# Context rows loaded as 112 and 13, and another order of VectorE's work in the shared expert and the routing

## What was changed

Each load of context rows is issued as two, of partitions 0 to 111 and 112 to 124; the load of the table of row numbers is split in the same way, at 96. In the shared expert VectorE makes its products as soon as each chunk is there: the choice of experts, the routing and the tables stand between them, TensorE's table products come one chunk later, and the quantisation of wq moves to the adding of the first half's results. The four scale rows of wp are spread by four products into one bank, in the second half's third result, and copied at once. In the second expert layer the choice for the first seven sequences is made during the last batch, and that of the eighth alone after it.

```diff
             def context(b):
                 if b >= Z:
                     sp.wait_ge(s.read_ps, b - Z + 1)
-                sp.dma_start(cx[:, b % Z, :, :], a["ctx"][b].rearrange("(p c) d -> p c d", p=MP)).then_inc(s.ctx_loaded[b % Z], 16)
+                rows = a["ctx"][b].rearrange("(p c) d -> p c d", p=MP)
+                for first, end in ((0, 112), (112, MP)):
+                    sp.dma_start(cx[first:end, b % Z, :, :], rows[first:end]).then_inc(s.ctx_loaded[b % Z], 16)
...
-                act.dma_start(idrow[:], idtab.rearrange("(t p) o -> t (p o)", p=P)).then_inc(s.idrow_loaded, 16)
+                rows = idtab.rearrange("(t p) o -> t (p o)", p=P)
+                for first, end in ((0, 96), (96, L0.NT)):
+                    act.dma_start(idrow[first:end, :], rows[first:end, :]).then_inc(s.idrow_loaded, 16)
...
-            weigh(L0)
-
             for h in range(2):
                 for n, (c, w) in enumerate(SCH):
                     act.wait_ge(s.gate_ps, len(SCH) * h + n + 1)
                     act.wait_ge(s.hs_ready, FREE + len(SCH) * h + n - 1)
                     act.activation(silg[0:w, n % 2, :], bank[2 * (n % 2)][0:w, 0:TH], ACT.Silu).then_inc(s.silg_ready, 1)
+                    if h == 0 and n == 1:
+                        weigh(L0)
...
-                    if g == 0 and h == 0 and n == 2:
+                    if g == 0 and h == 0 and n == 3:
...
-                pe.matmul(bank[6][0:S, 0:P], ones[:, 0:S], wdiag[:], start=True, stop=True).then_inc(s.swpb_ps, 1)
+                pe.matmul(bank[6][0:S, o * P:(o + 1) * P], ones[:, 0:S], wdiag[:, o, :], start=True, stop=True).then_inc(s.swpb_ps, 1)
...
-                    if h == 0 and n == 1:
+                    if h == 0 and n == 2:
                         tables(L0)
-                    if h == 0 and n == 3:
+                    if h == 0 and n == 4:
...
-                        spread_scale(0)
-            for o in range(1, DC):
-                spread_scale(o)
-            pe.wait_ge(s.wdiag_ready, DC + 1)
-            pe.wait_ge(s.shared_added, FREE + B)
+                        for o in range(DC):
+                            spread_scale(o)
             tiles(L0)
...
-            def route(L):
+            def choose(L, first, end):
 
                 K, E = L.K, L.E
-                for b in range(B):
+                n = end - first
+                for b in range(first, end):
                     last = dve.max(L.top[:, b, :], L.lg[:, b, :])
                 done(last)
-                dve.tensor_tensor(L.wexp[:], L.top[:], L.top[:, :, 0:1].broadcast_to([S, B, 8]), ALU.subtract).then_inc(routing.top_ready, 1)
-                for b in range(B):
+                last = dve.tensor_tensor(L.wexp[:, first:end, :], L.top[:, first:end, :],
+                                         L.top[:, first:end, 0:1].broadcast_to([S, n, 8]), ALU.subtract)
+                if end == B:
+                    last.then_inc(routing.top_ready, 1)
+                for b in range(first, end):
                     last = dve.max_index(L.topi[:, b, :], L.top[:, b, :], L.lg[:, b, :])
                 done(last)
-                done(dve.tensor_copy(L.eidx[:], L.topi[:]))
-                for b in range(B):
+
+            def mark_chosen(L, first, end):
+
+                K, E = L.K, L.E
+                done(dve.tensor_copy(L.eidx[:, first:end, :], L.topi[:, first:end, :]))
+                for b in range(first, end):
                     last = dve.tensor_tensor(L.onehot[:, b, :, :], iota64[0:S, 0:E].unsqueeze(1).broadcast_to([S, K, E]),
                                              L.eidx[:, b, 0:K].unsqueeze(2).broadcast_to([S, K, E]), ALU.is_equal)
                 done(last)
+
+            def route(L):
+
+                K, E = L.K, L.E
                 with nc.allow_low_precision("ones and zeros are exact in bf16"):
...
+                if not L.gated:
+                    shared_product(0, 4)
                 done(dve.tensor_reduce(L.rowk[:], L.prod, AX.X, ALU.add))
                 dve.memset(L.rowi[:, B * K:], 0)
                 dve.tensor_copy(L.rowi[:, 0:B * K], L.rowk[:].rearrange("p b k -> p (b k)")).then_inc(routing.rows_known, 1)
+                if not L.gated:
+                    further_experts(L)
...
-            route(L0)
...
-                dve.tensor_scalar(wdiag[:], ident[:], swp[:, o:o + 1], None, ALU.mult).then_inc(s.wdiag_ready, 1)
-
-            def take_scale(o):
-                dve.wait_ge(s.swpb_ps, o + 1)
-                return dve.tensor_copy(swpb[:, o * P:(o + 1) * P], bank[6][0:S, 0:P])
-
-            for h in range(2):
-                for n, (c0, w) in enumerate(SCH):
-                    dve.wait_ge(s.silg_ready, len(SCH) * h + n + 1)
-                    if n == 0:
-                        dve.wait_ge(s.shared_ps, FREE + (B // 2) * h)
-                    dve.tensor_tensor(hsT[0:w, n, :], silg[0:w, n % 2, :], bank[2 * (n % 2) + 1][0:w, 0:TH], ALU.mult).then_inc(s.hs_ready, 1)
-
-                    if h == 0 and 1 <= n <= 3:
-                        (tables, token_rows, further_experts)[n - 1](L0)
-                    if h == 1 and 2 <= n:
-                        copy_weights(0, n - 2)
-                    if n >= len(SCH) - DC:
-                        quantise_weights(h, n - len(SCH) + DC)
-                for t in range(B // 2):
-                    b = (B // 2) * h + t
-                    dve.wait_ge(s.shared_ps, FREE + b + 1)
-                    dve.tensor_tensor(x_all[:, b, :], bank[4 + t % 2][0:S, :], x_all[:, b, :], ALU.add).then_inc(s.shared_added, 1)
-                    if h == 1 and t < 2:
-                        copy_weights(1, 2 * t)
-                        copy_weights(1, 2 * t + 1)
-                    if h == 1 and t == 1:
-                        scale_diagonal(0)
-                    if h == 1 and t == 2:
-                        take_ids(L0)
-                        first_ids(L0)
-                        take_scale(0)
-                        scale_diagonal(1)
-                    if h == 1:
-
-                        dve.wait_ge(s.high_ready, t + 1)
-                        dve.tensor_tensor(wlo[:, t, :], wkvT[:, t, :], whi[:, t, :].bitcast(F32), ALU.subtract)
-            for o in range(1, DC):
-                last = take_scale(o)
-                if o + 1 < DC:
-                    scale_diagonal(o + 1)
-            last.then_inc(s.wdiag_ready, 1)
+                dve.tensor_scalar(wdiag[:, o, :], ident[:], swp[:, o:o + 1], None, ALU.mult).then_inc(s.wdiag_ready, 1)
+
+            def shared_product(h, n):
+                c0, w = SCH[n]
+                dve.wait_ge(s.silg_ready, len(SCH) * h + n + 1)
+                if n == 0:
+                    dve.wait_ge(s.shared_ps, FREE + (B // 2) * h)
+                dve.tensor_tensor(hsT[0:w, n, :], silg[0:w, n % 2, :], bank[2 * (n % 2) + 1][0:w, 0:TH], ALU.mult).then_inc(s.hs_ready, 1)
+
+            def shared_result(h, t):
+                b = (B // 2) * h + t
+                dve.wait_ge(s.shared_ps, FREE + b + 1)
+                dve.tensor_tensor(x_all[:, b, :], bank[4 + t % 2][0:S, :], x_all[:, b, :], ALU.add).then_inc(s.shared_added, 1)
+
+            def split_weights(t):
+
+                dve.wait_ge(s.high_ready, t + 1)
+                dve.tensor_tensor(wlo[:, t, :], wkvT[:, t, :], whi[:, t, :].bitcast(F32), ALU.subtract)
+
+            shared_product(0, 0)
+            choose(L0, 0, B)
+            mark_chosen(L0, 0, B)
+            shared_product(0, 1)
+            route(L0)
+            shared_product(0, 2)
+            tables(L0)
+            shared_product(0, 3)
+            token_rows(L0)
+            shared_product(0, 5)
+            for t in range(B // 2):
+                shared_result(0, t)
+                quantise_weights(0, t)
+
+            shared_product(1, 0)
+            shared_product(1, 1)
+            for n in range(2, len(SCH)):
+                shared_product(1, n)
+                copy_weights(0, n - 2)
+                quantise_weights(1, n - 2)
+            for o in range(DC):
+                scale_diagonal(o)
+            for t in range(B // 2):
+                shared_result(1, t)
+                if t < 2:
+                    copy_weights(1, 2 * t)
+                    copy_weights(1, 2 * t + 1)
+                if t < 2:
+                    split_weights(2 * t)
+                    split_weights(2 * t + 1)
+                if t == 2:
+                    take_ids(L0)
+                    first_ids(L0)
+                    dve.wait_ge(s.swpb_ps, DC)
+                    dve.tensor_copy(swpb[:], bank[6][0:S, :])
             tiles(L0)
...
+                if b == B:
+                    choose(L1, 0, B - 1)
...
+                if b == B:
+                    mark_chosen(L1, 0, B - 1)
+                    for half in range(2):
+                        dve.tensor_scalar(iotap[:, half * 64:(half + 1) * 64], iota64[0:S, :], half * 64.0, None, ALU.add)
...
             dve.wait_ge(s.logits_taken, B + B)
```

(10 more changed lines are left out.)

## What the kernel has to compute

```python
x = x + _L0_xattn_ref(_layernorm(x), ctx_2048, mask)      # softmax(x ctx^T / sqrt(512), masked) ctx
# L0_ffn: 64 experts, the 6 likeliest of each row, their weights renormalised
h = silu(einsum('th,eih->tei', x, experts_w1)); y = einsum('tei,ehi->teh', h, experts_w2)
routed_out = einsum('teh,te->th', y, combine)
g, u = split(x @ shared_gate_up.T); shared_out = silu(g) * u @ shared_down.T
x = x + routed_out + shared_out
# L1_xattn: 16 heads, int8 fake-quantised q and output projections (scales by row)
q = qdq(x) @ qdq(wq).T + bq; k, v = split(ctx @ wkv.T + bkv)
x = x + qdq(softmax(q k^T / sqrt(32)) v) @ qdq(wp).T + bp
# L1_ffn: 8 experts, the first choice of each row: silu(gate x) * (up x), down, times its weight
x = x + einsum('eth,te->th', out_e, combine)
```

## Baseline

| what | before |
| --- | --- |
| median of 3 runs | 1112.75 us (1104.76 to 1123.13) |
| profiled execution, its time | 1115.73 us |
| its span | 1113.8 us |
| PE busy in the span | 986.3 us (89%) |
| DVE busy in the span | 413.6 us (37%) |
| PE busy, 24 to 36 us, granted clock | 10.16 us, 0.73 |
| PE busy, 36 to 66 us, granted clock | 26.04 us, 0.94 |
| PE busy, 66 to 90 us, granted clock | 9.19 us, 0.76 |
| PE busy, 90 to 117 us, granted clock | 24.34 us, 0.84 |
| PE busy, 117 to 137 us, granted clock | 13.54 us, 0.74 |
| PE busy, 137 to 157 us, granted clock | 16.40 us, 1.00 |

### Profiler output for the unedited kernel

The page is one execution under the profiler, slowest core; times in us unless marked ns, Lnnn a source line. Parts: engine busy times, 40 slices in busy tenths (PEclk is TensorE's granted clock), DMA queues, the critical chain, the costliest instruction groups (busy, mean ns, idle before and its releaser), DMA issues.

```text
span 1113.8 us, 17618 instructions
## 1 busy us (share of the span) xinstructions
PE 986.3 (89%) x6073; PEld 700.6 (63%) x6073; DVE 413.6 (37%) x950; ACT 277.3 (25%) x680; POOL 279.4 (25%) x326
## 2 busy tenths in 40 slices
PE   3876789998999999999999986999999998639886
PEld 2434433436777767677777765777777776428664
DVE  3533571332111111111111116587778776452121
ACT  1211100011122212222122212555555555301100
POOL 1100037511111111121211155453334400002322
PEclk8987899999999999999999998999999999659898
DMA  8653927016999999999999972212231304116780
GB/s 223 183 172 114 380 111 218 0 57 216 333 349 339 343 349 345 347 349 352 341 351 341 338 227 83 76 53 63 77 95 51 87 26 157 34 32 219 264 310 12
DMA packets 75473, 223.26 MB, mean 200 GB/s; under 512 B 11161, under 2 KB 15597, under 8 KB 74920
## 3 DMA queue, kind: packets, MB, share of 16 engines
q1 hardware_dynamic: 48716, 163.98, 43.3%
q0 software_dynamic: 13696, 35.43, 10.4%
q10 hardware_dynamic: 13020, 23.31, 5.8%
HBM read 187.99 MB, written 37.56 MB: 203 GB/s over the span
## 4 chain that ended last, share of the span: by engine, by line
PE 60%; DMA 11%; DVE 8%; POOL 8%; issue 7%; SPq 3%; ACT 2%; POOLq 0%; DVEq 0%; ACTq 0%
PE ps L960 19%; PE ps L970 17%; PE ps L889 5%; PE ps L1022 5%; PE ps L1081 4%; DMA area_w<-in_ctxT 3%; POOL area_t L672 3%; PE ps L1103 3%; DMA area_h<-x3rows,outcur 3%; DMA xrows<-xn 2%; SPq L503 2%; PE ps L1110 2%; POOL clo_odd L689 2%; DMA area_q<-in_ctxT 1%; DMA out<-area_h,outcur 1%
## 5 line engine op out<-in xcount | busy, mean ns | idle before, releaser
L960 PE MATMUL ps<-area_t,area_w 128*128 128x128 f32 (+1 forms) x2160 | 253.0, 279 | 7.4 <-DVE area_t L1398 7.4
L960 PEld LDWEIGHTS ps<-area_t,area_w 128*128 128x128 f32 (+1 forms) x2160 | 248.2, 187 | 8.5 <-issue 8.5
L970 PE MATMUL ps<-area_w,area_t 128*128 128x512 f32 (+1 forms) x480 | 219.5, 593 | 0.2 <-issue 0.2
L1398 DVE COPY area_t<-ps 128x512 f32<-128x512 f32 x84 | 58.0, 691 | 353.8 <-PE ps L889 353.7
L628 POOL DMA_INDIRECT area_t<-xrows,idcur x72 | 69.1, 959 | 366.3 <-DVE idcur L1400 329.4
L970 PEld LDWEIGHTS ps<-area_w,area_t 128*128 128x128 f32 (+1 forms) x480 | 85.1, 191 | 77.0 <-issue 76.9
L747 ACT ACTIVATE area_t<-ps 128x256 f32<-128x256 f32 x80 | 30.7, 384 | 207.1 <-PE ps L960 207.0
L1022 PE MATMUL ps<-area_h,area_s 128*128 128x448 f32 (+1 forms) x192 | 78.2, 563 | 4.1 <-DVE area_h L1537 3.8
L753 ACT ACTIVATE area_t<-ps 128x512 f32<-128x512 f32 x70 | 41.8, 597 | 156.5 <-PE ps L970 156.5
L601 POOL TENSOR_TENSOR rstd<-veps,neghalf 112x1 f32<-112x1 f32 x32 | 20.5, 640 | 215.8 <-DVE veps L1297 161.8
L889 PEld LDWEIGHTS ps<-ident,area_t 128*128 128x128 f32 x336 | 42.3, 142 | 51.0 <-issue 45.6
(11 more groups left out here) (236 smaller groups left out, 1198.9 us busy)
## 6 DMA issues: line engine op xcount, KB each, us to landing
area_w<-in_w SPq DMA_DIRECT2D x70, 704.0 KB, 5.8
area_w<-in_w SPq DMA_DIRECT2D x70, 512.0 KB, 4.6
yrows<-area_t ACTq DMA_DIRECT2D x70, 256.0 KB, 5.8
area_w<-in_w2l SPq DMA_DIRECT2D x70, 192.0 KB, 5.8
yrows<-zeros SPq DMA_DIRECT2D x1, 10752.0 KB, 36.1
area_w<-in_ctxT SPq DMA_DIRECT2D x12, 750.0 KB, 21.8
area_w<-in_gate SPq DMA_DIRECT2D x10, 704.0 KB, 5.4
area_w<-in_up SPq DMA_DIRECT2D x10, 704.0 KB, 6.7
```

The source lines that it names most:

```text
L960: last = pe.matmul(bank[(2, 6)[n] + z][0:w, j * P:(j + 1) * P], w1[:, z, n, c * I + c0:c * I + c0 + w], xgT[:, z, c * P:(c + 1) * P], star ...
L970: last = pe.matmul(bank[4 + z], hT[0:w, z, j * P:(j + 1) * P], rhs, start=(j == 0), stop=(j == 2))
L1398: dve.tensor_copy(xgT[:, z, :], bank[z]).then_inc(L.s.xT_ready, 1)
```

## Measured

Change in run time: -4.4%.

| what | before | after |
| --- | --- | --- |
| median | 1113.01 us (1104.76 to 1123.13, 4 runs) | 1062.36 us (1056.71 to 1063.65, 4 runs) |
| ratio of the times | | 0.9559, 95% interval 0.9492 to 0.9625 |
| profiled span | 1113.8 us | 1061.9 us |
| a later set of runs | 1107.78 us (11 runs) | 1069.24 us (6 runs), ratio 0.9652, interval 0.9603 to 0.9702 |

The account below looks back on a forecast made before the run. The prediction held that the kernel waits for transfers up to about 117 us. Its terms, 22 + 9 + 4 + 2 = 37 us off 1112.75, gave 1076 us, 8 in 10 between 1063 and 1091.

Parts of the forecast that it names:

- the order in the shared expert: Shared expert: one more TensorE block before the first wait and the product set ahead bring 7 us, plus 2 of clock.
- the scales: End of the shared expert stage: spreading all scale rows at once takes the four-link exchange off, 4 us.
- the early choice: Second expert layer: choosing experts in advance hides most of 0.56 and 1.11 us and the marks behind TensorE's projection, 2 us.
- The main cause: Start to about 117 us: 125-row context loads run on about 5 of 16 DMA engines, delaying everything queued behind; 22 us.
- The rival: Row store slow from queue order and total bytes, not row count: only 13 us, 1099 us; within 2% given 0.07.
- the first term: First attention, up to about 117 us: 22 us from at most 23 idle, about 4 at the start, a little clock.

## Looking back

### Why the prediction was right in its mechanism and short in one term

- **What was forecast.** 1076 us with a range of 1063 to 1091, 37 us faster: 22 from the first attention, 9 from the order in the shared expert, 4 from the scales, 2 from the early choice. Measured were 1062.36 us (50.7 faster, 0.6 below the range) in the first set of runs and 1069.24 us (38.5 faster, within the range) in the second.
- **The main cause, and it was the one named.** The context rows, loaded as 125 partitions, ran on 5 of the 16 DMA engines and held up everything queued behind them. With the loads cut as 112 and 13 and nothing else changed, the kernel went from 1111.99 to 1083.18 us, 28.8 us of the whole, and the shared expert began 30.4 us earlier. With all the rest of the change and one load of 125 rows it took 1093.88 us, and TensorE again waited 15.6 us behind the row store.
- **The rival falls.** The prediction's way to little gain was that the row store is slow because of the queue's order and the bytes in it. The cut left both alone, and the store's transfer fell from 24.03 to 11.41 us. For this case the prediction gave the reordering 13 us (1099 us), which leaves out the 2 of the early choice; the kernel without the cut gained 18.1.
- **Why five engines.** On a plateau of such loads the 16 DMA engines were busy for 0.31 of the time, which is 5 of 16, at 128 GB/s; with loads of 62 and 63 rows that fell to 0.13, which is 2 of 16, at 47 GB/s, and the kernel took 1126.27 us in its one run, against 1093.88 with one load of 125. That two issues were made is therefore not what helps. The Trainium skill, in "DMA: Bandwidth & Descriptors", section "Why a DMA increments its semaphore by 16 and not by 1", says that a DMA runs on the largest number of engines up to 16 that divides the outermost size of both sides: 5 for 125 rows, 2 and 9 for 62 and 63, 16 and 13 for 112 and 13. By that rule, these traces agree: 128 GB/s on five and 47 on two are both some 25 GB/s for one engine.
- **The step that fell short: the size of the first term.** The prediction took 22 us for the first attention, from at most 23 us of TensorE's idle time between 24 and 117 us, about 4 at the start and "a little" from the clock. The stage became 26.0 to 31.5 us shorter in the five traces with 112 and 13. In the changed kernel's first trace idle time fell from 22.3 to 1.4 us, so almost all of it went; the begin moved by 5.0 us; and the same 234 products took 56.6 us at a granted clock of 0.95 and had taken 62.2 us at 0.82, 5.6 us less. The three make 31.5. In its second trace they were 18.2, 5.0 and 2.8 us. So the terms were the right ones, but 22 us is less than the idle time alone, and the clock was given next to nothing.
- **The order in the shared expert: right.** VectorE makes its products as soon as each chunk is there, with the routing in between. Forecast were 9 us, 7 of waits and 2 of clock; the stretch from the first chunk to the first result fell from 57.3 to 47.8 us (9.5), of which 7.8 us are idle time and 1.6 shorter work at a granted clock of 0.93 instead of 0.88. In the second trace it fell to 46.2 us. The wait for the chosen experts fell from 6.1 to 2.0 us, where 3 was expected, and the wait of 3.8 us for the product went. With the cut and without the new order the stretch stayed at 58.5 us.
- **The scales: right in the stage's size, not separated from its neighbour.** The four scale rows are spread at once instead of in turns. Forecast 4 us, found 3.8: from the first result to the expert tiles it took 87.2 us and not 91.0, to the same tenth in each of the six traces with the new form; in the two with the old one it was 91.0 and 91.6. But 1.13 us of the chain there were VectorE's last weight split, which the change moved too, and no run put the scales back alone.
- **The early choice: right in its stage, not to be seen in the time.** Forecast 2 us for choosing seven sequences' experts in advance, and 2.2 found in every trace, 14.9 to 12.7 us from the last logits to the first tile numbers. The kernel with the late choice measured 1073.17 us in one set and 1066.17 in another, the changed kernel 1062.36 and 1069.24. The last expert layer behind it varied by 6 us from trace to trace, 112.4 to 118.4 us, by how soon its gathers and stores landed.
- **What stays open.** The difference between the two sets, 50.7 and 38.5 us for one kernel: the changed kernel's median rose by 6.9 us, and that of the kernel before fell by 5.2. The changed kernel's two traces differ by 5.5 us in the first attention (its end at 77.4 or 82.9 us, with the store's transfer 9.35 or 12.2 us long) and by 2.5 in the last layer (112.4 or 114.9), with 1.6 taken back in the shared expert. All stages are measured against one trace of the kernel before, 1113.8 us long, while its median in the second set was 1107.78. A lucky first set is the likelier reading, as the kernel with the late choice gained 38.8 and 41.6 us and the two halves of the change add up to 46.9, but no run shows why one set lands sooner. Against the first set the forecast was too cautious by 13.7 us; that the second set met it within 1.5 us (38.5 for 37) is in part luck, as the first term was short in every trace. The table load in two pieces was not tried by itself.

### What to carry to other kernels

Look at the DMA share together with its rate: a queue that stays at a constant fraction, here 3 tenths and 127 GB/s, while something waits for it is likely running on few engines, and the partition count of the loads in flight says which load it is. Cut a load whose row count divides badly so that the large piece is a multiple of 16, as the 112 of 125 here; a cut at another place can be worse than none, as 62 and 63 were. When a stall goes away, count the work behind it at the faster clock too (2.8 to 6.5 us here), and count all of the idle time if nothing else in the stretch was waiting.

### What the runs showed of the hardware beyond what was expected

- With the last 13 rows as a load of their own the DMA engines stay at 9 tenths, while pieces of 62 and 63 rows make the first stage 57.1 us longer than that: the few engines that carry a piece set the pace, not the count of issues. "DMA: Bandwidth & Descriptors" of the Trainium skill, section "Rules for kernel authors", advises one transfer of 128 partitions over two to disjoint partition halves, since both halves use the same engines. Here one load has 125 partitions and not 128, and the measurement decides otherwise: two pieces of 112 and 13 were 28.8 us faster than one.
- Removing 20.9 us of idle time from TensorE also shortened the work itself by 5.6 us (granted clock 0.82 to 0.95); with the cut alone, 18.9 us less idle time went with 6.5 us less work (0.82 to 0.97).
- One kernel's median moved from 1062.36 to 1069.24 us between two sets of runs, further than the 2.2 us that one part of the change is worth; such a part is read from its stage, not from the whole time.
